# Keeping the scan's token order in a fused scan and mixture-of-experts kernel on eight cores

### Which function is being tuned?

```python
xn = layernorm(ln(x), ln_w, ln_b)
a  = gamma * tanh(xn @ Wa.T + Wa_b)          # [T, 32]
u  = xn @ WB.T + WB_b
a_hat, u_hat = fft(a), fft(u)                # a_hat also gated by sigmoid(2 - 2*|a_hat|)
h_hat[t] = a_hat[t] * h_hat[t-1] + u_hat[t]  # scan over the 512 tokens
y  = real(ifft(h_hat)) @ WC.T + WC_b + D_skip * ln(x)
x1 = x + ln(y)
z  = ln(x1)
t  = z * rsqrt(mean(z*z) + eps) * norm_scale
w  = softmax over the top 2 of (t @ gate_w + gate_b), scattered to 8 experts
f  = z + sum_e w[:, e] * (swiglu(t @ w1[e] + b1[e]) @ w2[e] + b2[e])
out = x1 + ln(f)
```

### What does the change do?

All tiles behind the scan keep the scan's order, token (l, c) at row 32 l + c. S is multiplied where it stands (no `near`), and the skip term by the 32-wide identity `fold` into 32 rows of a bank at a time (no `unfold`). H is not formed: m1 and m2 are multiplied each by itself, with a third plane of `mix` that holds the negated real part. X is loaded, and the output stored, tile by tile by transfers that permute the rows.

```diff
@@ -110,7 +110,6 @@
 
         XL = sb("XL", [P, L, D])
         X = sb("X", [P, TT, D])
-        unfold = sb("unfold", [P, L, P + 1])
         Z = sb("Z", [P, L, D])
         skip = sb("skip", [P, L, D])
         X1u = sb("X1u", [P, TT, D])
...
@@ -145,12 +144,10 @@
         ends = sb("ends", [NS, 2, 4])
         after = sb("after", [NS, 2, 2])
         carry = sb("carry", [P, 2])
-        near = sb("near", [P, 2, P])
         G = sb("G", [P, 2, C])
         m1 = sb("m1", [P, 2, L, C])
         m2 = sb("m2", [P, 2, L, C])
-        H = sb("H", [P, 2, P])
-        mix = sb("mix", [P, 2, D])
+        mix = sb("mix", [P, 3, D])
 
 
         tT = sb("tT", [P, T])
...
@@ -302,7 +296,9 @@
 
         @block.sync
         def _(sp):
-            by_tile = "(j p) d -> p j d"
+            def by_step(rows, j):
+                return rows[j * P:(j + 1) * P, :].rearrange("(c l) d -> l c d", l=L)
+
             sp.dma_start(XL[:], x.rearrange("(p l) d -> p l d", l=L)).then_inc(xl_in, 16)
             sp.dma_start(first_s[:], first).then_inc(first_in, 16)
             sp.dma_start(second_s[:], second).then_inc(second_in, 16)
...
@@ -311,13 +307,15 @@
                 sp.dma_start(w1_s[:, 2 * e:2 * e + 2, :], w1[:, 2 * e:2 * e + 2, :]).then_inc(w1_in[e], 16)
             sp.dma_start(w2_s[:], w2).then_inc(w2_in, 16)
 
-            sp.dma_start(X[:], x.rearrange(by_tile, p=P)).then_inc(x_in, 16)
+            for j in range(TT):
+                sp.dma_start(X[:, j, :], by_step(x, j)).then_inc(x_in, 16)
             sp.dma_start(b2_s[:], b2).then_inc(b2_in, 16)
 
             for t in ENDS:
                 sp.wait_ge(fin_done, t.stop)
-                sp.dma_start(out[t.start * P:t.stop * P, :].rearrange(by_tile, p=P), fin[:, t, :]).then_inc(out_done, 16)
-            sp.wait_ge(out_done, 16 * len(ENDS))
+                for j in range(t.start, t.stop):
+                    sp.dma_start(by_step(out, j), fin[:, j, :]).then_inc(out_done, 16)
+            sp.wait_ge(out_done, 16 * TT)
 
         @block.gpsimd
         def _(pool):
...
@@ -412,8 +410,9 @@
             act.activation(S[:, 0:2, :, :], bank[:, UHAT, 0:2 * P].rearrange("p (r l c) -> p r l c", r=2, l=L),
                            ACT.Identity).then_inc(ucol_done, 1)
             act.wait_ge(mixw_done, 1)
-            act.activation(mix[:], bank[:, MIXW, 0:2 * D].rearrange("p (r d) -> p r d", r=2),
+            act.activation(mix[:, 0:2, :], bank[:, MIXW, 0:2 * D].rearrange("p (r d) -> p r d", r=2),
                            ACT.Identity).then_inc(mix_done, 1)
+            act.activation(mix[:, 2, :], bank[:, MIXW, 0:D], ACT.Identity, scale=-1.0).then_inc(mix_done, 1)
 
 
             def round_w1(e):
...
@@ -424,16 +423,10 @@
                 act.wait_ge(w1_left, e + 1)
                 act.activation(w1_lo[:, e, :], bank[:, SPLIT[e % 2], :], ACT.Identity).then_inc(w1_split, 1)
 
-            act.wait_ge(unfold_set, 1)
-            act.activation(unfold[:, :, 0:P - L + 1:L], fold.rearrange("p (o c) -> p o c", o=1).to_broadcast([P, L, C]),
-                           ACT.Identity).then_inc(unfold_done, 1)
             act.activation(minus[:], ident, ACT.Identity, scale=-1.0).then_inc(minus_set, 1)
             for e in range(3):
                 round_w1(e)
             keep_w1_rest(0)
-            act.wait_ge(s_done, 1)
-            act.activation(near[:].rearrange("p r (c l) -> p r l c", l=L), S[:, 0:2, :, :],
-                           ACT.Identity).then_inc(near_done, 1)
             for e in range(1, BEFORE_H):
                 keep_w1_rest(e)
                 round_w1(e + 2)
...
@@ -532,7 +525,6 @@
             dve.memset(idle[:], 0.0).then_inc(idle_set, 1)
             dve.memset(two[:], 2.0).then_inc(two_set, 1)
             dve.memset(ones[:], 1.0).then_inc(ones_set, 1)
-            dve.memset(unfold[:], 0.0).then_inc(unfold_set, 1)
 
             dve.wait_ge(xl_in, 16)
             for i in range(PAIRS):
...
@@ -675,12 +667,10 @@
                 return planes.rearrange("p r (o c) -> p r o c", o=1).to_broadcast([P, 2, L, C])
 
             dve.wait_ge(s_done, 1)
-            loose(dve.tensor_tensor(m1[:], S[:, 2:3, :, :].to_broadcast([P, 2, L, C]), over_l(G[:]), ALU.mult))
-            loose(dve.tensor_tensor(m2[:], S[:, 3:4, :, :].to_broadcast([P, 2, L, C]), over_l(G[:, ::-1, :]), ALU.mult))
-            settle()
-            for r, op in enumerate((ALU.subtract, ALU.add)):
-                dve.tensor_tensor(H[:, r, :].rearrange("p (c l) -> p l c", l=L), m1[:, r, :, :], m2[:, r, :, :],
-                                  op).then_inc(h_done, 1)
+            dve.tensor_tensor(m1[:], S[:, 2:3, :, :].to_broadcast([P, 2, L, C]), over_l(G[:]),
+                              ALU.mult).then_inc(m_done, 1)
+            dve.tensor_tensor(m2[:], S[:, 3:4, :, :].to_broadcast([P, 2, L, C]), over_l(G[:, ::-1, :]),
+                              ALU.mult).then_inc(m_done, 1)
 
 
             def y_tile(j):
...
@@ -698,7 +688,7 @@
 
             for i in range(PAIRS):
                 stats(1, i, y_tile)
-            dve.wait_ge(x_in, 16)
+            dve.wait_ge(x_in, 16 * TT)
             for j in range(PT):
                 first_sum(j)
             stats(2, 0, x1u_tile, meanwhile=lambda: first_sum(PT))
...
@@ -911,12 +901,11 @@
                 row = slice(j * NS, j * NS + 1)
                 pe.matmul(tile_of(Y, j), ones[row, :], rows[row, 1, :], start=True, stop=False)
             pe.wait_ge(skip_done, 1)
-            pe.wait_ge(unfold_done, 1)
-            flat = unfold[:].rearrange("p l m -> p (l m)")
             for l in range(L):
                 for q in range(TT):
                     part_ = slice(q * NS, (q + 1) * NS)
-                    pe.matmul(tile_of(Y, q), flat[part_, l * P:(l + 1) * P], skip[part_, l, :], start=False, stop=False)
+                    pe.matmul(bank[l * C:(l + 1) * C, Y[q], 0:D], fold[part_, :], skip[part_, l, :], start=False,
+                              stop=False)
 
             def split_w1(e):
 
...
@@ -932,15 +921,16 @@
             pe.wait_ge(ucol_done, 1)
             for e in range(2):
                 split_w1(e)
-            def add_state(j, r, state, stop):
+            def add_state(j, r, state, k, stop=False):
                 part_ = slice(j * NS, (j + 1) * NS)
-                return pe.matmul(tile_of(Y, j), state[part_, r, :], mix[part_, r, :], start=False, stop=stop)
-
-            pe.wait_ge(mix_done, 1)
-            pe.wait_ge(near_done, 1)
+                return pe.matmul(tile_of(Y, j), state[part_, r, :, :].rearrange("p l c -> p (l c)"), mix[part_, k, :],
+                                 start=False, stop=stop)
+
+            pe.wait_ge(mix_done, 2)
+            pe.wait_ge(s_done, 1)
             for r in range(2):
                 for j in range(TT):
-                    add_state(j, r, near, False)
+                    add_state(j, r, S, r)
             for e in range(2, BEFORE_H):
                 split_w1(e)
             pe.wait_ge(dve_chain, near_end)
...
@@ -949,12 +939,14 @@
             keep_warm(WARM[2])
             pe.wait_ge(dve_chain, carry_end)
             keep_warm(WARM[3])
+            pe.wait_ge(m_done, 1)
+            for r in range(2):
+                for j in range(TT):
+                    add_state(j, r, m1, r)
+            pe.wait_ge(m_done, 2)
             for j in range(TT):
-                for r in range(2):
-                    if j == 0:
-                        pe.wait_ge(h_done, r + 1)
-                    last = add_state(j, r, H, r == 1)
-                last.then_inc(y_done, 1)
+                add_state(j, 0, m2, 2)
+                add_state(j, 1, m2, 1, True).then_inc(y_done, 1)
             for e in range(BEFORE_H, EARLY):
                 split_w1(e)
             keep_warm(WARM[4])
```

More of the change, by code:

```diff
@@ L173, in build @@
         x_in = sem("x_in")
-        unfold_set = sem("unfold_set")
-        unfold_done = sem("unfold_done")
         first_in = sem("first_in")
@@ L186, in build @@
         s_done = sem("s_done")
-        near_done = sem("near_done")
         gam_done = sem("gam_done")
@@ L215, in build @@
         skip_done = sem("skip_done")
-        h_done = sem("h_done")
+        m_done = sem("m_done")
         y_done = sem("y_done")
```

### What did one profiled run look like?

The page is one execution under the profiler, slowest core; times in us unless marked ns, Lnnn a source line. Parts: engine busy times, 40 slices in busy tenths (PEclk is TensorE's granted clock), DMA queues, the critical chain, the costliest instruction groups (busy, mean ns, idle before and its releaser), DMA issues.

```text
span 76.3 us, 1299 instructions; the slowest of 8 cores (75.4 to 76.3 us)
## 1 busy us (share of the span) xinstructions
PE 65.9 (86%) x424; PEld 47.4 (62%) x426; DVE 59.6 (78%) x230; ACT 42.8 (56%) x75; POOL 11.8 (15%) x25
## 2 busy tenths in 40 slices
PE   3997698798663999899999999999999999999600
PEld 1332463635121634498888876878889999999500
DVE  4087398999989699490999999853998997899960
ACT  6107789946794022679699999489995000030130
POOL 3039600000000166200650000000000000030150
PEclk9999999999999659999999999999999999999999
DMA  0888999995000000000000000000000000000202
GB/s 0 221 135 162 165 294 314 376 398 173 20 0 0 0 0 0 0 0 4 9 0 0 0 0 0 0 0 0 4 0 0 0 9 0 0 0 2 67 0 69
DMA packets 2406, 4.62 MB, mean 61 GB/s; under 512 B 216, under 2 KB 1504, under 8 KB 2272
## 3 DMA queue, kind: packets, MB, share of 16 engines
q1 hardware_dynamic: 2400, 4.54, 21.2%
HBM read 4.28 MB, written 0.26 MB: 60 GB/s over the span
## 4 chain that ended last, share of the span: by engine, by line
PE 62%; DVE 21%; ACT 4%; DMA 4%; issue 3%; POOL 2%; POOLq 1%
PE bank L1002 18%; PE bank L978 11%; PE bank L983 10%; PE bank L979 10%; DMA XL<-in_x 4%; PE bank L859 4%; PE bank L927 3%; ACT L410 2%; PE bank L937 1%; PE bank L1052 1%; DVE q L618 1%; DVE q L620 1%; DVE st L505 1%; PE bank L1036 1%; DVE p L586 1%
## 5 line engine op out<-in xcount | busy, mean ns | idle before, releaser
L859 PE MATMUL bank<-idle 128*128 128x512 bf16 x46 | 13.1, 435 | 2.4 <-DVE idle L532 1.2
L1002 PEld LDWEIGHTS bank<-w_s,lin 128*128 128x128 f32 x128 | 14.4, 192 | 0.1
L1002 PE MATMUL bank<-w_s,lin 128*128 128x128 f32 x128 | 14.5, 275 | 0.0
L978 PE MATMUL bank<-tT_hi,w_hi 128*128 128x512 f32 (+1 forms) x34 | 13.3, 393 | 0.3 <-ACT tT_hi L450 0.3
L979 PE MATMUL bank<-tT_hi,w_lo 128*128 128x512 f32 (+1 forms) x34 | 12.9, 382 | 0.0
L983 PE MATMUL bank<-tT_lo,w_hi 128*128 128x512 f32 (+1 forms) x34 | 12.7, 383 | 0.0
L467 ACT ACTIVATE glu<-bank,b1g 128x512 f32<-128x512 f32 x16 | 10.9, 689 | 2.4 <-PE bank L983 2.3
L859 PEld LDWEIGHTS bank<-idle 128*128 128x128 bf16 x48 | 4.8, 110 | 10.6 <-issue 3.8
L461 ACT ACTIVATE lin<-bank,b1l 128x512 f32<-128x512 f32 x16 | 10.9, 689 | 0.2
L781 DVE SCALAR_TENSOR_TENSOR acc<-bank,wts,acc 128x128 f32<-128x128 f32 x32 | 9.9, 346 | 1.1
L766 DVE SCALAR_TENSOR_TENSOR lin<-glu,lin 128x1024 f32<-128x1024 f32 (+1 forms) x9 | 9.9, 1105 | 0.8
(11 more groups left out here) (139 smaller groups left out, 83.9 us busy)
## 6 DMA issues: line engine op xcount, KB each, us to landing
w_s<-in_w SPq DMA_DIRECT2D x4, 512.0 KB, 11.0
w_s<-in_w SPq DMA_DIRECT2D x1, 1024.0 KB, 14.7
third_s<-in_third SPq DMA_DIRECT2D x1, 364.0 KB, 6.4
XL<-in_x SPq DMA_DIRECT2D x1, 256.0 KB, 3.2
X<-in_x SPq DMA_DIRECT2D x1, 256.0 KB, 13.8
second_s<-in_second SPq DMA_DIRECT2D x1, 128.0 KB, 4.4
out<-fin SPq DMA_DIRECT2D x1, 128.0 KB, 1.9
out<-fin SPq DMA_DIRECT2D x2, 64.0 KB, 1.5
```

Of the source, the lines that this page charges most:

```text
L859: pe.matmul(bank[:, to, :], idle[:, 0:P], idle[:], start=True, stop=True)
L978: pe.matmul(dst, w1_hi[:, e, c], tT_hi[:, t], start=True, stop=False)
L1002: return pe.matmul(to, hid[:, e, h, j * P:(j + 1) * P], w2_s[:, e, h * D:(h + 1) * D], start=(h == 0), stop=(h == HB - 1))
```

### What were the times without the change?

| what | value |
|---|---|
| time, median of 3 runs (lowest to highest) | 77.88 us (77.85 to 78.14) |
| the profiled execution, its own time | 78.07 us |
| its span, slowest core (all cores) | 76.3 us (75.4 to 76.3) |
| mean granted TensorE clock of the cores | 0.977 to 0.992 |
| busy share of PE, PEld, DVE, ACT, POOL | 86%, 62%, 78%, 56%, 15% |
| X load, 256 KB: issued at, issue to landing | 7.2 us, 13.8 us |
| output stores: 128 KB, then two of 64 KB, issue to landing | 1.9 us, 1.5 us |

### What was expected?

The prediction took the carry products to bound the kernel where the change acts. From 77.9 us, minus 0.4 there and plus 0.7 at the last store, it forecast 78.2 us, between 77.3 and 78.9.

### What happened to the run time?

New time over old: 1.007, so slower.

The changed kernel takes 78.57 us (median of six runs, 78.40 to 78.77) against 78.03 us before, measured on the same chips: ratio 1.007, 95% interval 1.0051 to 1.0088, so slower by 0.54 us. The profiled execution took 78.59 us; its slowest core has a span of 76.8 us, its granted clock was 0.991.

A forecast was written before the change was run, and what follows sets the result against it.

The forecast's parts named there:

- the carry products: Up to the first statistics of Y: two H additions (0.61 us) dropped, eight products added, a gain of 0.4 us.
- the last store: At the kernel's end: the permuting store costs +0.65 us on the last transfer, perhaps 0.1 more from queueing.
- a store that costs nothing: Strongest way to the other side: stores still spread over sixteen engines, the 0.4 us gain stays, 77.4 us; faster 0.22.
- The engines: At the last store: if only four DMA engines serve it, each has 32 rows, 0.87 us, against eight rows, 0.22 us.
- the gain would reach the end: After the first Y tile: a chain to 32 us, then TensorE nearly without a gap, so the gain should reach the end.
- The copies: The near copy, the unfold copy and its memset had slack, so dropping them gives nothing.
- X: Load of X: would land some 2.6 us later, still before it is read at 27.3 us.

### Why was the prediction right, and where its sizes were off?

The prediction was 78.2 us (77.3 to 78.9) from a time before of 77.9: a gain of 0.4 us at the carry products and a loss of 0.7 us at the last store. The kernel took 78.57 us against 78.03 before, so the direction and both mechanisms held. The sizes did not: the loss at the store was 1.08 us, and the gain 0.34 us up to the experts and 0.51 with an effect that was not foreseen. It is luck that this effect brought the gain back to near what was counted on, and the range of 1.6 us was wide enough to hold a store that costs nothing as well (77.4). Nor was the outcome favoured by much: slower had a chance of 0.40, within 0.5% one of 0.38.

**The main cause is the output store.** With nothing but the permuting stores put into the kernel before, it took 79.10 us against 78.07 (ratio 1.0122, 1.0102 to 1.0142). With the change complete but the stores writing each tile's rows in place, it took 77.47 us (ratio 0.9907, 0.9881 to 0.9932). The stretch from VectorE's last instruction to the end, on which nothing but the last stores works, was 1.97 us before, 3.05 after the change, and 1.98 with the rows in place. It lies wholly on the path.

**The engines.** The prediction took it that the store's pattern, whose slowest dimension has four entries (the steps l), is served by four of the sixteen DMA engines, and counted 0.65 to 0.75 us for it from 27 ns for a 512-byte row: 32 rows in a line instead of eight. No trace or run of the kernel before shows four engines, nor the 0.7 us of the sum that rests on them: they were the author's assumption. What the runs showed in its place is 1.08 us, of which 0.72 go with the slowest dimension of 4 in place of 32. The DMA share stood at 0.26 to 0.29 during the stores; it rose to 0.55 when the slowest dimension had 8 entries, and to 0.77 when it had 32 (the highest window of 0.2 us in each; with 32 the packets of a store lie within 0.36 us on the slowest core). The stretch to the end was 3.05, 2.64 and 2.33 us, a store had 4, 8 and 16 packets of four bytes, and 4, 8 and 10 packets were in flight at once, in the median. A packet of 512 bytes took 27 ns in the median, before and after. So the number of engines, estimated from these counts and shares, is 4, 8 and 16 for a slowest dimension of 4, 8 and 32, as assumed for 4; no other size was tried.

**What the prediction did not count** is the pattern itself. With the same kind of permutation but 32 as slowest dimension, the packets went as quickly as before (0.36 and 0.35 us for a store), and the end still came 0.35 us later than with rows in place (2.33 against 1.98 us; 77.89 us in time against 77.47). About 0.2 us of it is the issue: 566 ns in place of 350 on the queue's engine. The rest lies between the end of the issue and the first packet (0.65 us in place of 0.50 for the last store of core 4); no run here splits it further. This 0.35 us is the largest miss of the sum, a term that the prediction did not have. (It also counted from 77.9 us, and the median of all six runs of the kernel before is 78.03.)

**The carry products.** The prediction had VectorE lose the two additions, 0.61 us, and TensorE pay a part of it back with eight more products, for a net 0.4 us up to the first statistics of Y. Measured was 0.31 us (1.98 to 1.67). Eight products (16 instructions) took about 0.5 us to start and not 0.4, so when m2 was done (24.63 us) TensorE was still at those of m1, and began those of m2 at 24.90, 0.27 us after m2, where the prediction allowed 0.12. With VectorE summing H again, but in the scan's order, it was 1.89 us, so leaving the sum out is worth 0.22 us of this stretch, and writing it in the scan's order the other 0.09. In time that kernel took 78.99 us, 0.3 to 0.4 more than the changed one, with two of its cores at the lower clock (0.50 for 3.4 us).

**What follows.** The prediction said that the gain would reach the end, and it does: from the start of m1 to the first product of the experts it is 8.31 us before (on the five cores whose granted clock stayed at 1.00 there) and 7.97 after. The changed kernel without its permuting stores took 0.60 us less than the kernel before, the 0.34 and 0.17 us among them. On top of the 0.34 came 0.17 us in the experts' stretch, 39.63 to 39.46 us, which the prediction had not foreseen. It is an effect of memory places: with the dropped tiles allocated again but unused, the same instructions took 39.63 us.

**The copies** (S to `near`, the fold to `unfold`) were said to have slack. That agrees with the stretches: what is listed above accounts for the difference without them, but they were not put back alone.

**X.** Its load was said to land about 2.6 us later and still in time. It was in time: from the first statistics of Y to its sum with X it was 1.83 us, 1.86 before, and nothing waited for X. It came later by 1.7 us, not 2.6: over the eight cores the last row of the loads was moved at 18.8 to 20.4 us before (median 19.6), and at 19.9 to 22.0 after (median 21.3); the sum with X starts at 26.5 at the earliest. On the slowest core alone one would not see it (20.4 before, 20.1 after). Here are windows of core 3, before and after, with the DMA share in the column before the last:

```profile
...
20.00:21.00 1.00, 0.56 (x3) 0.07 (x1) 0.93 (x8) 1.00 (x3) 0.00 (x0) 1.00 0.00 0
...
```

```profile
...
20.00:21.00 1.00, 0.08 (x1) 0.09 (x2) 0.87 (x7) 0.98 (x3) 0.00 (x0) 1.00 0.26 59
21.00:22.00 1.00, 0.95 (x4) 0.22 (x4) 0.86 (x6) 1.00 (x1) 0.00 (x0) 1.00 0.10 26
...
```

The sum by what was measured: -0.34 (products and order, up to the experts), -0.17 (places), +1.08 (the store: 0.35 for its pattern, 0.72 for the slowest dimension of 4): +0.57 us, beside +0.54 measured. It is a sum of medians over the cores. The time goes by the slowest core, where the start of m1 came 0.51 us later and the lower clock of before was worth another 0.5; these two nearly cancel between the two profiled executions, so that the sum meets the time so closely is in part luck.

### What carries over to other kernels?

The transfers that permute were not free where the kernel waited for the last of them (1.08 us). In such a place look at the DMA share of its windows (0.27 with 4 as slowest dimension, 0.55 with 8, 0.77 with 32), and try an order of its dimensions in which the slowest is a large one (here 32 in place of 4). Here the slowest dimension of 4 cost 0.72 us and the pattern of three dimensions another 0.35, more than the 0.34 us that keeping the scan's order gained in the middle. For the load of X, which had slack, the same pattern cost nothing that the runs show: it came 1.7 us later and was not waited for. Look at all cores for this: the slowest alone does not show it.

### What did the runs show of the hardware that was not expected?

- The place of tiles in memory alone moved TensorE's stretch of 39.6 us by 0.17 us (median product 392 or 398 ns), the same within 0.03 us on all eight cores.
- The issue of a store with a third dimension took 524 to 680 ns on the queue's engine, against 332 to 428 ns for two dimensions. Of the four X loads, the third held the queue for 5.03 us on the slowest core (4.7 to 7.0 over the eight); nothing waited for what stood behind it.
- In the kernel before, three of eight cores had a granted clock of 0.50 for 3.4 us after TensorE's wait for H (on core 4 that wait ended at 24.60 us and the lower clock began at 25.3), and reached the experts 0.5 us later (8.81 against 8.31 us). Windows of core 4 before, then of core 2 after the change (the column before the last two is the granted clock):

```profile
...
24.00:25.00 1.00, 0.40 (x6) 0.40 (x10) 0.74 (x3) 0.00 (x0) 0.00 (x0) 1.00 0.00 0
...
26.00:27.00 1.00, 1.00 (x3) 0.48 (x2) 0.97 (x7) 0.00 (x0) 0.51 (x1) 0.50 0.00 0
...
```

```profile
...
24.00:25.00 1.00, 0.65 (x20) 0.66 (x21) 0.63 (x2) 0.00 (x0) 0.00 (x0) 1.00 0.00 0
...
26.00:27.00 1.00, 1.00 (x5) 0.32 (x4) 0.97 (x8) 0.05 (x1) 0.46 (x1) 1.00 0.00 0
...
```

Over all profiled executions, 7 of the 24 cores of kernels that form H had it, and none of the 40 cores of those that don't. TensorE starts its products sooner without H (0.48 us after the start of m1, against 1.2) and waits for them 0.41 us, against 1.17. Whether that is the reason was not tried, and in the kernel before the five cores whose clock stayed at 1.00 waited the same 1.17 us. In each of the three kernels that form H, the slowest core of the profiled execution is one of these seven; how much of the 0.5 us reaches the median time is not separated from the rest.
